# A graph network kernel: the last 79 steps of one aggregation run inside the dense stage that follows it

## What was changed

The aggregation behind the logarithm ends after 160 steps. The other 79 run in the exponential stage: gathers start six iterations before its first tile, the selections four before, the sums two before and the adds one before, and from then on there is one step in each iteration. Their gathered rows lie in four slots in `w_own`, whose weight (`wc`) is loaded at the last four tiles instead of spread over the stage. Because `Z` is still read, the stage writes its product to a second table, `Z_LAST`. Tile t's squares wait for t adds of the late steps, not for the whole aggregation.

```diff
+LATE = N_STEPS - N_CHUNKS
+EARLY = 6
...
-def staggered(n, steps):
-
-    for i in range(n + max(0, max(lag for lag, _ in steps))):
+def staggered(n, steps, early=0):
+
+
+    for i in range(-early, n + max(0, max(lag for lag, _ in steps))):
         for lag, step in steps:
...
+    Z_LAST = dram("Z_LAST", (N_PAD, 2 * D), f16)
...
+        late_rows = w_own[:].rearrange("p a k n -> p (a k n)").rearrange("p (s n) -> p s n", s=4)
...
-                sp.dma_start(Z[rows(t), :], zout[t % 3].rearrange("p a n -> p (a n)")).then_inc(sem[f"z_put{t % 3}"], 16)
+                sp.dma_start((Z_LAST if mode == "exp" else Z)[rows(t), :], zout[t % 3].rearrange("p a n -> p (a n)")).then_inc(sem[f"z_put{t % 3}"], 16)
...
+                if mode == "exp":
+                    if t >= N_TILES - 4:
+                        load_slice(sp, st, st.jobs, t - (N_TILES - 4))
+                elif t % 8 == 4 and t // 8 < 4 * len(st.jobs):
...
-            staggered(N_TILES, [(0, turn), (1, multiply)] + ([(0, tables)] if st is stages[SOURCE_STEPS] else []))
+            steps = [(0, turn), (1, multiply)]
+            if st is stages[SOURCE_STEPS]:
+                steps += [(0, tables)]
+            if mode == "exp":
+                steps = [(T, turn), (T + 1, multiply), (-2, lambda j: sum_up(st, 4, j) if j < LATE else None)]
+            staggered(N_TILES, steps, EARLY if mode == "exp" else 0)
...
             def squares_of_sums(t):
-                if t == 0:
-                    act.wait_ge(*st.at("added"))
+                act.wait_ge(*st.at("added", t))
...
+                steps = [(T, high), (H, hidden), (O, out_high), (0, squares_of_sums), (2, tanh), (Y + 2, weights)]
+                square_of_offset, select = selections(act, st)
+                act.wait_ge(*st.at("summed"))
+                steps += [(-4, lambda j: square_of_offset(j) if j < LATE else None),
+                          (-3, lambda j: select(j) if j < LATE else None)]
...
                 steps = [(S + 2, shift), (3, exp_factor), (Y, move_on), (O, out_low), (S, statistics), (T, low),
-                         (S, aggregate), (0, weights)]
+                         (S, aggregate), (Y + 2, weights), (-1, add_step(dve, st, 4))]
...
-                staggered(N_TILES, [(1, norm), (S + 1, spread), (T, clear)])
+                def gather_late(j):
+                    if j == 0:
+                        pool.wait_ge(*st.at("own_product"))
+                    if j < LATE:
+                        gather(pool, st, j)
+                staggered(N_TILES, [(-EARLY, gather_late), (1, norm), (S + 1, spread), (T, clear)], EARLY)
...
+        def gather(pool, st, i):
+
+            if i >= st.slots or st.mode == "exp":
+                pool.wait_ge(*st.at("summed", i - st.slots + 1))
+            elif i == SIX:
+                pool.wait_ge(*st.at("cleared", 1))
+            step = st.steps[i]
+            pool.indirect_dma_start(out=step_rows(st, i), out_offset=None, in_=Z_LAST if st.order is order_s else Z,
+                                    in_offset=bass.IndirectOffsetOnAxis(ap=st.order["index"][:, step:step + 1], axis=0),
+                                    bounds_check=N_PAD - 1, oob_is_err=False)\
+                .then_inc(sem[f"gather{i % st.slots}"], 16)
...
+        def sum_up(st, bank, i):
+
+            nc.tensor.wait_ge(*st.at("selected", i + 1))
+            nc.tensor.wait_ge(*st.slot("gather", i, st.slots))
+            if i >= 4:
+                nc.tensor.wait_ge(*st.at("added", place_of_sum(st)["step", i - 4] + 1))
+            its = step_rows(st, i)
+            nc.tensor.matmul(banks[bank + i % 4][:], SEL[:, i % 4], its[:, 0:D], start=True, stop=False)
+            nc.tensor.matmul(banks[bank + i % 4][:], SEL[:, i % 4], its[:, D:2 * D], start=False, stop=True)\
+              .then_inc(sem["summed"], 1)
```

## The computation

```python
def _L1_gnn_ref(x, src, dst, W, b):
    ...
    tangent = _logmap0(x)
    h = tangent @ W.T + b
    sums = jax.ops.segment_sum(h[src], dst, num_segments=N)
    deg = jax.ops.segment_sum(jnp.ones_like(dst, dtype=h.dtype), dst, num_segments=N)
    neigh = sums / jnp.maximum(deg, 1.0)[:, None]
    return _expmap0(neigh)          # tanh(|v|) * v / |v|

def _L2_gnn_ref(x, wc, wn, bias, edge_index):
    alpha = x @ wc
    beta = x @ wn
    src, dst = (edge_index[0], edge_index[1])
    sums = jax.ops.segment_sum(beta[dst], src, num_segments=x.shape[0])
    ...
    return alpha + gamma + bias

x = x + _L1_gnn_ref(h, src, dst, L1_gnn_W, L1_gnn_b)
h = jnp.maximum(_layernorm(x, axis=-1), 0.0)
x = x + _L2_gnn_ref(h, L2_gnn_wc, L2_gnn_wn, L2_gnn_bias, edge_index)
```

## Baseline

| | |
|---|---|
| median of 3 (us) | 4466.59 (4460.16 to 4469.51) |
| the profiled execution (us) | 4469.37 |
| its span (us) | 4467.3 |
| PE, DVE, ACT, POOL busy, share of the span | 89%, 66%, 54%, 55% |
| last add of the aggregation behind the logarithm, start (us) | 2556.5 |
| first add of the aggregation behind the exponential, start (us) | 2874.9 |
| one add of a step on VectorE (ns) | 751 |
| one gather of a step on GpSimd (ns) | 1003 |

### Profiler output for the unedited kernel

How to read it: one execution, slowest core, us unless ns; L and a number is a source line. 1 busy time by engine, 2 the same in 40 slices (tenths; PEclk the granted TensorE clock), 3 DMA queues, 4 the chain that set the end, 5 groups by cost and what they waited for, 6 DMA issues and landing times. The chain is left out here.

```text
span 4467.3 us, 64987 instructions
## 1 busy us (share of the span) xinstructions
PE 3984.2 (89%) x18443; PEld 1932.5 (43%) x18443; DVE 2938.3 (66%) x4935; ACT 2409.0 (54%) x5748; POOL 2478.2 (55%) x2401
## 2 busy tenths in 40 slices
PE   4699999999999999989867589999899979999698
PEld 3244444554445544444411144444355538666232
DVE  8565677446775457767655577677677756777577
ACT  0155566555663346657766666566444433555499
POOL 0000677765770047755477633477688857777232
PEclk6599999999999999999965699999999995998799
DMA  0398676876767766679754489666555547888698
GB/s 5 117 318 295 212 203 201 175 173 199 204 199 234 261 222 201 196 238 304 260 145 135 132 286 300 235 204 196 182 189 189 188 152 205 279 273 267 207 357 308
DMA packets 492100, 965.58 MB, mean 216 GB/s; under 512 B 98638, under 2 KB 101070, under 8 KB 491747
## 3 DMA queue, kind: packets, MB, share of 16 engines
q1 hardware_dynamic: 358772, 645.06, 44.2%
q0 software_dynamic: 132976, 316.38, 24.9%
HBM read 706.13 MB, written 358.38 MB: 238 GB/s over the span
## 5 line engine op out<-in xcount | busy, mean ns | idle before, releaser
L597 PE MATMUL psum<-w_out,ring 128*128 128x512 f16 x5760 | 1332.1, 381 | 69.7 <-DVE ring L1009 65.8
L1208 POOL DMA_INDIRECT ring<-Z,index_d x837 | 839.5, 1003 | 605.6 <-DMA Z<-ring 317.6
L597 PE MATMUL psum<-w_own,room 128*128 128x512 f16 x3840 | 995.7, 381 | 23.6 <-DMA room<-HT 21.3
L1281 DVE SCALAR_TENSOR_TENSOR acc<-psum,inverse_d,acc 128x512 f32 x956 | 718.0, 751 | 354.5 <-PE psum L1227 218.0
L597 PEld LDWEIGHTS psum<-w_out,ring 128*128 128x128 f16 x5760 | 549.7, 98 | 687.1 <-DVE ring L1009 103.0
L1246 ACT ACTIVATE sel_ring<-square,ones 128x128 f16<-128x128 f16 x1195 | 480.0, 402 | 585.8 <-PE psum L1227 583.2
L878 ACT ACTIVATE ring<-psum 128x512 f16<-128x512 f32 x480 | 286.4, 597 | 826.9 <-PE psum L778 813.8
L597 PEld LDWEIGHTS psum<-w_own,room 128*128 128x128 f16 x3840 | 373.6, 98 | 493.6 <-DMA room<-HT 47.5
L1226 PE MATMUL psum<-ring,sel_ring 128*128 128x512 f16 x1076 | 428.6, 398 | 92.4 <-issue 41.3
L1227 PE MATMUL psum<-ring,sel_ring 128*128 128x512 f16 x1076 | 432.6, 402 | 0.0
L1239 ACT ACTIVATE square<-lane_row,minus_d 128x128 f16<-128x128 f32 x956 | 383.6, 402 | 30.2
(11 more groups left out here) (267 smaller groups left out, 6157.9 us busy)
## 6 DMA issues: line engine op xcount, KB each, us to landing
Z<-ring SPq DMA_DIRECT2D x400, 256.0 KB, 4.1
HT<-ring SPq DMA_DIRECT2D x320, 256.0 KB, 3.8
room<-HT SPq DMA_DIRECT2D x320, 256.0 KB
AGG_A<-sums SPq DMA_DIRECT2D x160, 264.0 KB, 4.0
acc<-in_L_gnn_bs SPq DMA_DIRECT2D x160, 256.0 KB, 4.7
X<-acc SPq DMA_DIRECT2D x160, 256.0 KB, 4.0
room<-X SPq DMA_DIRECT2D x160, 256.0 KB, 3.3
acc<-in_x SPq DMA_DIRECT2D x80, 256.0 KB, 5.5
```

The lines of the kernel that those rows point to most:

```text
L597: ins = nc.tensor.matmul(bank_[:], left[:, a, k, :], w[:, b, k, :], start=(k, a, b) == PARTS[0], stop=(k, a, b) == PARTS[-1])
L1208: pool.indirect_dma_start(out=step_rows(st, i), out_offset=None, in_=Z, in_offset=bass.IndirectOffsetOnAxis(ap=st.order["index"][:, i:i + ...
L1281: dve.scalar_tensor_tensor(its, banks[i % 4][:], st.order["inverse"][:, bass.ds(t, 1)], its, ALU.mult, ALU.add)\
```

## Timing with the edit

The kernel needs nearly the same time, 0.34% less.

The changed kernel took 4451.54 us (median of 14 executions, 4443.89 to 4458.55) and the kernel before 4466.46 us in the same comparison (14 executions). The ratio is 0.9966, with a 95% interval of 0.9959 to 0.9974: faster by about 15 us, where about 41 were forecast.

The account below looks back on a forecast made before the run. GpSimd's gathers were taken to pace the aggregation and TensorE to fill the exponential stage: 4466.6 - 103 + 49 + 12 = 4425 us, with 4400 to 4456 us in 8 of 10 cases.

Parts of the forecast that it names:

- The aggregation gets shorter by 103 us: Aggregation behind the logarithm: GpSimd's gathers set its pace, so taking out 79 steps at 1.30 us saves 103 us.
- The stage's front gets about 12 us longer: Front of the exponential stage: about 22 steps fall there at the gathers' pace, adding some 12 us.
- The tiles that carry a step take 4.35 us in place of 3.49, 49 us in all: Exponential stage: work and waits on GpSimd's roots make 4.35 us a tile; 57 tiles pay 0.86 us, 49 us.
- the number of tiles that pay: Exponential stage: 57 tiles would each pay 0.86 us for a late step, 49 us.
- TensorE's own work makes 3.95 us a tile: Exponential stage: two more matmuls at 0.23 us each raise TensorE from 3.49 to 3.95 us a tile.
- The DMA engines would be nearly full at 3.75 us a tile: Exponential stage: a gather adds 0.64 us to 3.11 us of DMA time a tile, 3.75 us, leaving little air.
- The weights of the next stage at the last tiles cost about nothing: End of the exponential stage: loading the next stage's weights at the last tiles costs about nothing.
- The way in which it would end slower: Exponential stage: turns lock behind one another with DMA full, 5.2 us a tile, 97 us, total 4473 us; slower: 0.06.

## Afterwards

### Why the prediction was right in its direction and too high in its gain

**The aggregation gets shorter by 103 us: right.** The steps came every 1.30 us before (185 gathers in 240 us, 1.00 us each and 0.30 us between them) and after, and the exponential stage began 107.5 us earlier, 4.5 us better than forecast.

**The stage's front gets about 12 us longer: right.** From the first squares to the first product it was 25.9 us before and 38.4 us after, 12.5 us more. 18 of the 79 sums (and 22 gathers) pass there at the gathers' pace, while TensorE has little else to do.

**The tiles that carry a step take 4.35 us in place of 3.49, 49 us in all: this was the step that failed, in its size.** They took 4.88 us from 2550 to 2750 us, and between its first and its last product the stage is 78.5 us longer, 29.5 us more than forecast. With the 4.5 us gained ahead of it that accounts for a gain of 15 us where 41 were forecast. The mechanism was named: the late gather stands first in GpSimd's turn and waits for TensorE's sum, the square root and the inverse root stand behind it on every fourth tile, VectorE's turn begins with the shift that needs them, and the low half comes too late for the product. All of that happened. It was sized at 0.4 us a tile on top of TensorE's own 3.95 us, and this term was less than half of what it should have been. With the gather alone moved to the end of GpSimd's turn the kernel took 4401.92 us (ratio 0.986 to the kernel before), and with the gather issued one iteration later instead 4403.46 us (0.987); the stage then ran at 4.02 and 3.98 us a tile. So the order costs 4.88 - 4.02 = 0.86 us a tile, twice what was taken, and 47 us in all by the ratios (0.9966 and 0.9860). That is the main cause of the small gain: without it the change is worth about 63 us, with it 15. A smaller part of the miss is the number of tiles that pay: 61 tiles carried a sum beside their product, at 4.78 us on average, where 57 were taken.

Two parts make up 0.82 of the 0.86 us.

- *Idle time.* TensorE idled 1.00 us a tile before products in the changed kernel and 0.46 us with the gather last: 0.54 us a tile, above all from gaps of 2.5 to 3.4 us every fourth tile (ten of them, 3.04 us on average). The prediction took about 2 us a gap. It had the shift come about 4 us after TensorE's turn, which it did (4.2 us after the end of the sum in one turn, 2568.78 to 2573.01 us); what was too small is how late the product then was. VectorE's shift waited 2.8 us each time, and itself took 0.56 us in place of 0.13.
- *The clock.* The prediction had TensorE at full speed all along, as the trace of before shows it (granted clock 1.00 in the steady part of the stage). Behind seven of the ten gaps the granted clock fell to 0.50 inside the next product, and it was 0.93 on average from 2550 to 2750 us: the product behind a gap of 2.55 us took 4.15 us, and one behind 3.19 us took 4.11 us, where others take 2.76 us. A product's matmuls were busy 3.05 us a tile against 2.77 us: 0.28 us a tile that was in no term. In both kernels with the gather moved the clock stood at 1.00 from 2550 to 2700 us and the 2.77 us were back. The Trainium skill, in "TensorE: Matmul & The Clock Gate", Part 1, says of the slow level that "the default state is throttled, and activity releases the throttle". These rows agree: behind the gap of 2.55 us the granted clock was 0.50 from 2577.5 us on and 1.00 again by 2581 us, with TensorE at work all the while.

**TensorE's own work makes 3.95 us a tile: close, and 0.1 us too high.** With the order out of the way and no rows moved a tile took 3.85 us, 0.36 us more than before the change, where two more matmuls had been sized at 0.46 us. That the 4.02 us with the rows lie so near 3.95 is in part luck, as they hold 0.17 us of transfers that were in no term.

**The DMA engines would be nearly full at 3.75 us a tile: right, but that this costs nothing was wrong by a little.** With the gather last their share was 0.92 of 4.02 us, 3.70 us. Keeping all gathers and waits but moving no rows took the time from 4451.54 to 4432.46 us, and in the better order from 4401.92 to 4385.43 us. So the rows of the late gathers cost 16 to 19 us, for which the prediction had no term. As the main cause they are ruled out: with hardly any bytes and the old order the kernel is still 47 us slower (4432.46 against 4385.43 us) than with hardly any bytes and the new one.

**The weights of the next stage at the last tiles cost about nothing: as far as the traces show, right.** From the last product of the stage to the first product of the next aggregation's own part it was 5.0 us before (2861.1 to 2866.1) and 5.1 us after (2844.6 to 2849.7). No run moved them alone.

**The way in which it would end slower** was all turns locking behind one another, with the DMA full, at 5.2 us a tile. It came about in part: the gather behind TensorE, the roots behind the gather, VectorE behind the roots and TensorE behind VectorE on every fourth tile, but with the DMA share at 0.76 and at 4.88 us a tile. That left the change a third of its forecast gain.

### What to carry to other kernels

Work that is moved into a full stage brings its waits along, and an engine that runs its stream in order hands such a wait to everything behind it: put the instruction that waits for another engine's present turn last, or let it wait for the turn before. Here one line of the order was worth 47 us, three times the 15 us that the change gained as it stood. Follow such a wait to the engine that bounds the stage, and price a gap on TensorE with what its clock can take after it, not with the gap alone: here 30.4 us of gaps were followed by products that took 11.7 us more than usual.

### What the runs showed of the hardware that was not expected

- A pause of TensorE that the granted clock outlasts can still be paid for behind it. In the exponential stage of the changed kernel, where TensorE is busy 80% of the time, the clock stood at 1.00 through a pause of 2.55 us and fell to 0.50 about 1.2 us into the next product of 12 matmuls, which took 4.15 us in place of 2.76.
- The length of the pause alone does not tell whether this happens. From 2550 to 2750 us seven pauses (2.53 to 3.36 us) were followed by a product of 4.10 to 5.30 us, and three (2.78, 3.33 and 3.33 us) by one of 2.76 us. With the gather last one pause of 1.75 us was followed by 4.39 us (at 2722 us) and one of 1.96 us by 2.76 us; with the old order and no rows moved one of 1.96 us was followed by 4.45 us. What decides between them is open.
- VectorE's shift of 128x4 took 0.13 us before (127 to 132 ns) and 0.56 us (556 to 559 ns, 13 times out of 13) where it waited for GpSimd's inverse root. It then starts together with GpSimd's clearing of a tile (shift 2573.01 to 2573.57 us, clearing 2572.95 to 2573.55 us). With the gather last it as a rule no longer starts with the clearing, and its median was 0.154 us, but one that ran beside a gather's issue took 0.64 us. The Trainium skill, in "GPSIMD Engine Reference", section 1, lists GpSimd's SBUF interfaces as shared with VectorE, with contention for VectorE's instructions that have two inputs in SBUF; the shift has two such inputs, so the 0.56 us agree, but no run was made to separate this from other reasons.
- Adding the gathers' rows to a stage whose DMA share was already 0.89 did not stretch it by their full DMA time. The rows took 0.50 us a tile of the DMA engines (3.70 us with them, 3.20 without; 0.64 was the estimate), and the stage ran at 4.02 us a tile with them and 3.85 us without, 0.17 us apart.
